# One product per group for the rows of minus the maximum, and logits with the weights stationary

**Profile.** How to read it: one execution, slowest core, us unless ns; L and a number is a source line. 1 busy time by engine, 2 the same in 40 slices (tenths; PEclk the granted TensorE clock), 3 DMA queues, 4 the chain that set the end, 5 groups by cost and what they waited for, 6 DMA issues and landing times. The chain is left out here.

```text
span 1836.5 us, 26832 instructions
## 1 busy us (share of the span) xinstructions
PE 1602.8 (87%) x9790; PEld 789.6 (43%) x9790; DVE 1241.5 (68%) x2136; ACT 888.1 (48%) x1582; POOL 431.8 (24%) x543
## 2 busy tenths in 40 slices
PE   7499999797999997979999979899997687999993
PEld 3023324445223244452332444523323436888872
DVE  5588854875788758757888587578877644664443
ACT  2067784351677742526777425267774251111111
POOL 4300003402000035011000350110002301566663
PEclk9589999897999998978999989789999797999996
DMA  5800001814000018231000182310000413455594
GB/s 183 183 8 1 2 1 55 207 45 114 20 1 2 1 50 207 51 93 41 2 1 2 44 208 56 93 41 1 1 2 12 111 48 104 85 106 115 113 266 115
DMA packets 108255, 128.21 MB, mean 70 GB/s; under 512 B 17244, under 2 KB 81756, under 8 KB 108124
## 3 DMA queue, kind: packets, MB, share of 16 engines
q1 hardware_dynamic: 95836, 109.71, 21.7%
q0 software_dynamic: 12288, 16.79, 5.5%
HBM read 84.49 MB, written 40.79 MB: 68 GB/s over the span
## 5 line engine op out<-in xcount | busy, mean ns | idle before, releaser
L965 ACT ACTIVATE pT<-banks 128x512 f32<-128x512 f32 x1184 | 645.1, 595 | 280.1 <-PE banks L1639 167.8
L1172 DVE TENSOR_REDUCE nmf<-banks 128x1 f32<-128x1024 f32 x512 | 604.8, 1220 | 138.9 <-PE banks L1581 137.7
L1639 PE MATMUL banks<-qst,kst 99*128 99x512 bf16 x1024 | 350.3, 389 | 16.5 <-DMA qst<-nmT 7.1
L1581 PE MATMUL banks<-kst,qst 96*128 96x512 bf16 x1024 | 327.9, 405 | 33.0 <-DMA kst<-k_parts 23.0
L1673 PE MATMUL banks<-pT,V 128*32 128x512 f32 x2048 | 274.6, 608 | 17.3 <-ACT oT L953 12.2
L1639 PEld LDWEIGHTS banks<-qst,kst 99*128 99x128 bf16 x1024 | 96.0, 97 | 310.8 <-ACT pT L965 186.7
L784 POOL CAST nmp<-nmf 128x16 bf16<-128x16 f32 x64 | 12.8, 200 | 834.3 <-issue 760.9
L1581 PEld LDWEIGHTS banks<-kst,qst 96*128 96x128 bf16 x1024 | 98.6, 101 | 149.2 <-DVE nmf L1172 37.1
L1167 DVE TENSOR_REDUCE nmf<-banks 128x4 f32<-128x616 f32 x128 | 99.8, 798 | 62.7 <-PE banks L1575 55.1
L1041 ACT ACTIVATE kst<-banks 128x512 f32<-128x512 f32 x64 | 38.1, 597 | 203.3 <-PE banks L1903 177.3
L973 ACT ACTIVATE nmT<-banks 6x1024 bf16<-6x1024 bf16 x64 | 64.8, 1013 | 135.0 <-PE banks L1623 111.0
(11 more groups left out here) (201 smaller groups left out, 2218.0 us busy)
## 6 DMA issues: line engine op xcount, KB each, us to landing
qst<-q_parts SPq DMA_DIRECT2D x48, 256.0 KB, 6.4
kst<-k_parts SPq DMA_DIRECT2D x48, 256.0 KB, 4.5
qst<-in_w SPq DMA_DIRECT2D x16, 512.0 KB
qxs<-in_w SPq DMA_DIRECT2D x16, 512.0 KB
q_parts<-kst SPq DMA_DIRECT2D x48, 128.0 KB, 2.4
qxs<-qx_parts SPq DMA_DIRECT2D x24, 256.0 KB, 4.9
qst<-qx_parts SPq DMA_DIRECT2D x24, 256.0 KB
kst<-in_xT SPq DMA_DIRECT2D x4, 1024.0 KB, 5.0
```

What stands on the lines that cost most here:

```text
L965: act.activation(pT[:, n % RING_P, :], PS[:, banks[what, n], :], ACT.Exp, scale=scale).then_inc(s_ex, 1)
L1172: dve.tensor_reduce(nmf[:, m % 2, j, t:t + 1], scores.rearrange("p a n -> p (a n)"), AX.X, ALU.max, negate=True).then_inc(s_smu, 1)
L1581: ins = pe.matmul(pair[:, half, :], qst[0:KQ, h, t * P:(t + 1) * P], kst[0:KQ, h, half * N:(half + 1) * N], start=True, stop=True)
L1639: ins = pe.matmul(ps, kst[0:KM, head, kc * P:(kc + 1) * P], qst[0:KM, head, cols], start=True, stop=True)
```

**Starting point.**

| what | value |
|---|---|
| time, median of 3 (range) | 1840.87 us (1837.96 to 1842.05) |
| profiled execution, its own time | 1838.62 us |
| span of its trace | 1836.5 us |
| TensorE, busy | 1602.8 us (87%) |
| VectorE, busy | 1241.5 us (68%) |
| ScalarE, busy | 888.1 us (48%) |
| GpSimd, busy | 431.8 us (24%) |
| granted clock, whole span | 0.926 |
| granted clock from 443 to 450 us | 0.50 |
| granted clock from 450 to 464 us | 0.50 |
| TensorE's share of the chain that ended last | 30% |

**Computes.**

```python
attn = softmax(einsum('bhqd,bhkd->bhqk', query, key) / scale, axis=-1)
x = layernorm(x + self_attention(x))
p_attn = softmax(where(mask == 0, NEG, q @ k.T / sqrt(dk)), axis=-1)
x = layernorm(x + cross_attention(x, ctx, mask))
probs = softmax(einsum('bsd,ed->bse', x, choice_w), axis=-1)     # 8 logits per token
G, I = top_k(swapaxes(probs, -1, -2), 256)
h = silu(einsum('bekd,edf->bekf', x_in, w1))
x_mlp = einsum('bekf,efd->bekd', h, w2)
out = zeros_like(x).at[b_idx, I].add(G[..., None] * x_mlp)
x = layernorm(x + out)
```

**Modification.** The three parts of minus the maximum of a group are laid out as 48 columns (three parts, two heads, eight tiles of tokens) instead of 6 columns in each of 8 tiles. One transposing product turns them, where there were eight. ScalarE copies 48 partitions of 128 elements instead of 6 partitions of 1024, and the DMA that writes the same three rows of the stack reads 48 partitions.

The logits were 16 products with 128 tokens stationary and 8 columns of weights moving. They become 8 products with the 8 columns of weights stationary and 256 tokens moving, in four column groups of the array. The result has experts on partitions, and VectorE turns it in blocks of 32 by 32 before it takes the maximum.

```diff
--- before.py
+++ after.py
@@ -329,9 +329,9 @@
         Vx = sb("Vx", [P, H, V32])
         Vr = sb("Vr", [P, NG, V32])
         nmf = sb("nmf", [P, 2, G, T])
-        nmr = sb("nmr", [P, T, G])
-        nmp = sb("nmp", [P, 2, T, 3 * G], BF16)
-        nmT = sb("nmT", [3 * G, 2, S], BF16)
+        nmr = sb("nmr", [P, G * T])
+        nmp = sb("nmp", [P, 2, 3 * G * T], BF16)
+        nmT = sb("nmT", [3 * G * T, 2, P], BF16)
         rz = sb("rz", [P, H])
         blocks = sb("head_blocks", [P, N])
         heads_by_token = z[:, :, :].rearrange("p t d -> p (t d)").rearrange("p (n k) -> p n k", k=P)
@@ -572,7 +572,7 @@
             def load_minus_max(b, n, rows):
 
                 sp.wait_ge(s_ne, b * 2 * NG + n + 1 + START)
-                sp.dma_start(rows[KQ:KM, :, :], nmT[:, n % 2, :]).then_inc(s_nl[n % 2], 16)
+                sp.dma_start(rows[KQ:KM, :, :].rearrange("k h (t n) -> k (h t) n", n=P), nmT[:, n % 2, :]).then_inc(s_nl[n % 2], 16)
 
             def heads_of(stack, mc):
                 return stack[:, mc * 8:(mc + 1) * 8, :]
@@ -778,17 +778,17 @@
                 for g in groups:
                     m = g0 + g
                     p, steps = m % 2, (b * 2 * NG + m) * 3
-                    minus = nmf[:, p, :, :].rearrange("p g t -> p t g")
+                    minus = nmf[:, p, :, :].rearrange("p g t -> p (g t)")
+                    top, middle, low = [nmp[:, p, k * G * T:(k + 1) * G * T] for k in range(3)]
                     wait_apart(pool, s_smu, b * SM_ALL + n0 + (g + 1) * sm_group,
                                s_nt, b * 2 * NG + max(0, m - 1) + START)
-                    pool.tensor_copy(nmp[:, p, :, 0:G], minus).then_inc(s_np, 1)
+                    pool.tensor_copy(top, minus).then_inc(s_np, 1)
                     pool.wait_ge(s_np, steps + 1)
-                    pool.tensor_tensor(nmr[:, :, :], minus, nmp[:, p, :, 0:G], ALU.subtract).then_inc(s_np, 1)
+                    pool.tensor_tensor(nmr[:, :], minus, top, ALU.subtract).then_inc(s_np, 1)
                     wait_apart(pool, s_np, steps + 2)
-                    pool.tensor_copy(nmp[:, p, :, G:2 * G], nmr[:, :, :]).then_inc(s_np, 1)
+                    pool.tensor_copy(middle, nmr[:, :]).then_inc(s_np, 1)
                     pool.wait_ge(s_np, steps + 3)
-                    pool.tensor_tensor(nmp[:, p, :, 2 * G:3 * G], nmr[:, :, :], nmp[:, p, :, G:2 * G],
-                                       ALU.subtract).then_inc(s_nm, 1)
+                    pool.tensor_tensor(low, nmr[:, :], middle, ALU.subtract).then_inc(s_nm, 1)
 
             def rsqrt(b, n):
                 for half in range(2):
@@ -970,7 +970,7 @@
                         m = g0 + n
                         act.wait_ge(s_nt, b * 2 * NG + m + 1 + START)
                         act.wait_ge(s_nl[m % 2], 16 * (b * NG + m // 2) + START)
-                        act.activation(nmT[:, m % 2, :], PS[0:3 * G, banks[what, n], :].bitcast(BF16),
+                        act.activation(nmT[:, m % 2, :], PS[0:3 * G * T, banks[what, n], :].bitcast(BF16)[:, 0:P],
                                        ACT.Copy).then_inc(s_ne, 1)
                 empty(units - 1)
 
@@ -1240,7 +1240,8 @@
             def shift_logits(at):
                 idx = at.nth("lg")
                 ready(at, idx)
-                lgp = PS[:, at.bank(idx), 0:T * E].rearrange("p (t e) -> p t e", e=E)
+                link(dve.transpose(blocks[:, 0:T * V32], PS[:, at.bank(idx), 0:T * V32]))
+                lgp = blocks[:, 0:T * V32].rearrange("p (t e) -> p t e", e=V32)[:, :, 0:E]
                 link(dve.tensor_reduce(lgm[:, :], lgp, AX.X, ALU.max))
                 dve.tensor_tensor(lg[:, :, :], lgp,
                                   lgm[:, :].rearrange("p (t e) -> p t e", e=1).to_broadcast([P, T, E]),
@@ -1618,9 +1619,8 @@
                         m = g0 + n
                         pe.wait_ge(s_nm, b * 2 * NG + m + 1)
                         bank_free(what, n)
-                        rows = PS[0:3 * G, banks[what, n], :].bitcast(BF16)
-                        for t in range(T):
-                            ins = pe.transpose(rows[:, t * P:(t + 1) * P], nmp[:, m % 2, t, :], identb[:, :])
+                        rows = PS[0:3 * G * T, banks[what, n], :].bitcast(BF16)
+                        ins = pe.transpose(rows[:, 0:P], nmp[:, m % 2, :], identb[:, :])
                         ins.then_inc(s_nt, 1)
                     elif what == "st":
                         g, k = divmod(n, per)
@@ -1810,10 +1810,12 @@
             def logits(at):
                 taken_upto(at, at.nth("x2T", 3) + 1)
                 ps = item(at, at.nth("lg"))
-                for t in range(T):
-                    for c in range(C):
-                        ins = pe.matmul(ps[:, t * E:(t + 1) * E], xT[:, c, t * P:(t + 1) * P], wch[:, c, :],
-                                        start=(c == 0), stop=(c == C - 1))
+                for c in range(C):
+                    tokens = xT[:, c, :].rearrange("p (t j r) -> p j t r", j=TILES, r=V32)
+                    for j in range(TILES):
+                        ins = pe.matmul(ps[V32 * j:V32 * j + E, 0:T * V32], wch[:, c, :], tokens[:, j, :, :],
+                                        start=(c == 0), stop=(c == C - 1), tile_position=(0, V32 * j),
+                                        skip_group_check=True)
                 ins.then_inc(s_item, 1)
 
             def self_attention(at, b, order):
```

**Estimate beforehand.** The prediction took TensorE to set the pace in the attention stages. Its terms 18 + 13 + 3 + 4.5, given as 38 us, came off 1840.9 us to make about 1803 us, with a range from 1788 to 1820.

**Effect.** Change in run time: -1.7%.

| | before | after |
|---|---|---|
| time, median | 1841.46 us (4 runs, 1837.96 to 1842.86) | 1809.95 us (4 runs, 1809.62 to 1811.05) |
| span of the traced execution | 1836.5 us | 1807.5 us |
| TensorE, ScalarE busy | 1602.8, 888.1 us | 1559.8, 848.5 us |

The ratio after to before is 0.983, with a 95% interval from 0.9816 to 0.9845: 31.5 us faster, where 38 had been forecast. One of the five executions of the kernel with eight turning products, further down, took 1981.4 us at a granted clock of 0.80, where all others had 0.92 to 0.93; it is left out of its ratio.

A forecast was written before the change was run, and what follows sets the result against it.

The forecast's parts named there:

- four terms of the sum: Forecast gains: self attention 18 us, cross attention 13, logits in three sequences 3, logits in the last sequence 4.5.
- A turn lies on TensorE's path in self attention: Self attention: a turn costs about 0.7 us on the path, of which 0.1 to 0.25 us is left.
- 0.55 us for each of 32 turns, 18 us: Self attention: the cheaper turn saves 0.55 us at each of 32 turns, 18 us.
- 0.4 us for each of 32 turns of cross attention, 13 us: Cross attention: ScalarE has more slack, so only the transposes' share is saved, 0.4 us per turn, 13 us.
- Logits of 6.99 us become about 2 us, less 0.4 us for VectorE's turn: Logits: two half-width bursts at half clock take about 2 us; after VectorE's turn, 4.5 us is saved per sequence.
- In three of four sequences the DMA of minus the maximum would swallow all but 1 us of the logits' gain: Next self attention waits for a DMA behind traffic independent of the logits; 1 us counted each, 3 us.
- The full 4.5 us in the last sequence: Last sequence's logits: no next self attention waits there, so the whole 4.5 us counts.
- The way to end slower: DMA's 48 short pieces land later, each of 64 groups waits 0.8 us more: about 1890 us; slower had chance 0.03.

**Why the prediction was right, and which terms were too large.**

The kernel became 31.5 us faster, 1841.46 to 1809.95 us, and the main cause is the turning of the rows of minus the maximum, with one product and a copy of 128 elements per partition where there were eight products and a copy of 1024. With the logits put back and only the new turn left, the kernel still took 1817.3 us, 24 us less than before. Direction, range and the stage that pays were forecast; all four terms of the sum were too large. In the two traces, which lie 29.0 us apart, they gave 14.8, 7.4, 0.2 and 3.9 us where 18, 13, 3 and 4.5 had been forecast. Another 3.4 us came from a stretch that nobody had counted on, and the start of the program took 0.7 us more. So part of how close the total came is luck. (As written the four terms add up to 38.5 us and not 38; before rounding they are 17.6, 12.8, 3 and 4.5, which make 37.9.)

**A turn lies on TensorE's path in self attention, and 0.1 to 0.25 us of its 0.7 us would be left.** This held. The period from one burst of products with the values to the next, with a turn between them, fell from 3.57 to 3.00 us beside an undisturbed 2.84, so 0.16 us is left. Eight products in place of one bring it to 3.40 us, the old length of ScalarE's copy to 3.31 us. Both parts had been named, the transposes and the copy on ScalarE. The traces add where the copy is felt: a weight load of TensorE waits for it to leave its bank of PSUM, 24 times and 15.0 us in sum before the change, never after it at that line, and 24 times and 15.1 us with the long copy put back.

**0.55 us for each of 32 turns, 18 us.** The four self attentions, from their first product that needs the rows ("first st") to their end, gave 14.8 us, at the same mean granted clock of 0.983 before and after. Only 24 of the 32 turns stand in such a period; they give 24 x 0.57 = 13.7 us. Four stand ahead of the first st and so outside these stretches; from the first st to the second turn the four stages took 0.5 us more. The last four stand where no maxima are left, and from them to the end of the stage 1.6 us was gained. The step that missed is to multiply the steady cost by all turns.

**0.4 us for each of 32 turns of cross attention, 13 us.** The cost per turn was right once the stage runs evenly: the last three distances between turns fell from 7.62, 8.06 and 7.65 to 7.25, 7.68 and 7.27, and with the product issued eight times they returned to the old values. The two stretches that hold these turns nevertheless gave only 2.1 + 5.3 = 7.4 us. Of the 5.6 us that are missing, 1.5 us was lost ahead of the first turn, where nothing is edited: from the end of self attention to it the four sequences took 250.0 us at a mean granted clock of 0.884 before, and 251.5 us at 0.878 after. With the first group's rows issued early the same stretch took 257.0 us at 0.847, so it goes with the clock. The rest is missing in the openings: the 12 distances between the last four turns gave 4.5 us, which is the forecast rate, but the 16 from the first turn to the fifth gave 3.9 us where that rate makes 6.4, and from the last turn to the end of the stage 0.4 us. In the openings ScalarE's copy now waits for an earlier DMA to leave its buffer, 19.5 us over the program instead of 7.9; whether that is what keeps the gain small there was not isolated.

**Logits of 6.99 us become about 2 us, less 0.4 us for VectorE's turn.** They took 1.89 us, and the turn 0.45 us. The Trainium skill, "TensorEngine Tiling (Array Packing)", section "When to Use Tiling", names this form, a stationary-streaming swap with four column groups where the moving side has at most 32 columns, and the trace agrees that it pays: 6.99 / 1.89 = 3.7 times.

**In three of four sequences the DMA of minus the maximum would swallow all but 1 us of the logits' gain.** The mechanism was right and the 3 us were still too much: from the logits' start to the first st of the next self attention the three sequences took 58.0 us before and 57.8 us after. Of the 15.3 us saved on the logits there, 15.1 us came back as wait. Three runs show why. With the DMA of that first group issued ahead of the residual load and the two stores (1 MB each), this stretch fell from 19.0 us to 11.83 us in the first sequence, and the kernel from 1809.95 to 1791.4 us. In that order the old logits cost 4.58 us per sequence in the stretch and 14.7 us in the whole; in the order of the changed kernel they cost nothing in the stretch and 7.3 us in the whole (4 to 5 us either way on both wholes). The transfers' place in the queue does not depend on the logits: twelve loads of the context keys take 7.64 us to issue, the three transfers follow, and the rows of minus the maximum, ready at 443.87 us, are issued at 448.88 and waited for until 457.48. From the first issue of the twelve loads to that product it is 19.56 us before the change, 19.73 after it, and 19.69 after it with the old logits. The Trainium skill, "DMA: Bandwidth & Descriptors", section "Queues, rings and completion order", says that each DMA engine consumes descriptors in ring order; the two orders agree with it: 8.6 us from issue to use for 12 KB behind 3 MB, and nothing waited for ahead of them.

**The full 4.5 us in the last sequence.** There the logits gave 5.1 us and the stretch from them to the end took 1.2 us more, which leaves 3.9.

**The way to end slower**, 48 short pieces landing so much later that every group waits, did not come. In the steady part of self attention the period is 0.16 us above an undisturbed one, with no wait for that DMA in it, and with the rows issued first none is left in front of the first product after the logits either.

The 3.4 us that had not been forecast came from the stretch between cross attention and the logits, with no edited instruction in it. It took between 20.1 and 23.1 us per sequence in all seven kernels that were traced. In the first three sequences it was 21.5 us where 2.7 to 3.6 us of it stood at the granted clock of 0.50, and 22.8 to 23.1 us where 6.2 to 7.3 us did. So it goes with the clock, whatever the kernel; no run varied the clock alone.

**What to carry to other kernels.**

Before a gain ahead of a stage is counted, find what the stage's first instruction waits for and follow it back to its place in the DMA queue: a 12 KB transfer that is needed next belongs ahead of the 1 MB transfers that are needed later. Here that order alone was worth 18.5 us, and it decides whether the faster logits count in three of the four sequences. Eight small transposes into one bank were better done as one wide one here, and such a cost is read as the difference of two periods of the schedule, once with it and once without, then multiplied only by the repetitions that stand in the steady part.

**What the runs showed of the hardware.**

- 16 f32 products with 8 moving columns and 128 stationary ones took 6.99 us at a granted clock of 0.50; 8 products with 256 moving columns, in four column groups, took 1.89 us at the same clock.
- ScalarE's copy out of PSUM follows the elements per partition and not the partitions: 6 x 1024 elements 1.01 us, 48 x 1024 elements 1.02 us, 48 x 128 elements 0.27 us.
- The issue of one small DMA took 3.07 us when three transfers of 1 MB had just been issued in its queue, and 0.77 us ahead of them.
- The half clock lasts through the stretch after the logits in either order: the granted clock is 0.50 from 438.5 to 457.5 us in the changed kernel, with the long wait in it, and still 0.50 from 437 to 449 us with the rows issued first, without that wait. The earlier start was won by order alone, at the same clock. It is not so in every kernel: with eight turning products the granted clock was 1.00 from 449.7 to 453.1 us, after the logits and ahead of the wait for the DMA.
